# A sums stage with an attention beside it: nine more tiles ahead of TensorE's wait for the attention's weights

## The edit

TensorE's part of the attention gets `pause(9)` between the product of the convolution's shift and the wait for the attention's weights. ScalarE's first exponentials go from turn 31 to turn 40, and GpSimd's splitting of the head weights starts at tile 22 instead of 12.

```diff
-FILL_FROM, EXP_AT = 12, (31, 9)
+FILL_FROM, EXP_AT = 22, (40, 9)
...
                 yield from pause(3)
                 yield from conv_weights.shift_product(pe)
+                yield from pause(9)
                 pe.wait_ge(loaded, 96)
```

## The program it belongs to

```python
xn = _batchnorm(x, norm1_g, norm1_b)
msg = xn[edge_index[0]]
agg = jax.ops.segment_sum(msg, edge_index[1], num_segments=N)
...
q, k, v = (heads(h_dense, Wq), heads(h_dense, Wk), heads(h_dense, Wv))
...
qf = phi(q, True)                                   # exp(u - diag - max) / sqrt(M) + KEPS
kf = phi(k, False) * mask[:, None, :, None]
kv = jnp.einsum('bhnm,bhnd->bhmd', kf, vm)
z = 1.0 / (jnp.einsum('bhnm,bhm->bhn', qf, kf.sum(axis=2)) + KEPS)
attn = jnp.einsum('bhnm,bhmd->bhnd', qf, kv) * z[..., None]
attn = attn.transpose(0, 2, 1, 3).reshape(B, MAXN, D) @ Wo
h_attn = attn[batch, pos]
return _batchnorm(conv_out + h_attn + h, norm2_g, norm2_b)
```

## Where the time went without the edit

| | |
|---|---|
| time, median of 3 | 3833.98 us |
| profiled execution | 3832.15 us |
| span of its profile | 3830.5 us |
| TensorE / VectorE / GpSimd / ScalarE busy | 87% / 69% / 52% / 37% |
| first tile product of the stage | 1919.24 us |
| end of the last one | 2077.06 us |
| first transfer of the join behind it | 2080.99 us |

### Profiler output for the unedited kernel

One profiled execution on the slowest core, in us unless ns is written; L12 is line 12 of the kernel. 1 busy time (PEld: TensorE's weight loads), 2 busy tenths in 40 slices (PEclk: granted clock), 3 DMA queues, 4 the chain that ended last, 5 costly groups with the idle time before them and its releaser, 6 DMA issues. The chain is left out here.

```text
span 3830.5 us, 61755 instructions
## 1 busy us (share of the span) xinstructions
PE 3324.5 (87%) x15228; PEld 2487.9 (65%) x15228; DVE 2630.1 (69%) x5868; ACT 1406.4 (37%) x3144; POOL 2002.1 (52%) x2301
## 2 busy tenths in 40 slices
PE   6999999939999799999777999588796669975999
PEld 4888888826666577777523887577684137741777
DVE  5333333339999599999823998799343768853899
ACT  0111111108999566666533111355212112221222
POOL 1111111156666399999754776334574657754332
PEclk9999999969999899999888999677798989998999
DMA  3333333355555344444297666577452979978898
GB/s 115 119 116 116 116 116 116 116 159 151 162 161 163 119 139 144 143 142 142 90 286 255 210 217 195 188 256 251 124 169 82 315 268 305 309 278 308 273 295 266
DMA packets 400003, 717.77 MB, mean 187 GB/s; under 512 B 101226, under 2 KB 103833, under 8 KB 399770
## 3 DMA queue, kind: packets, MB, share of 16 engines
q1 hardware_dynamic: 333610, 524.76, 41.4%
q0 software_dynamic: 66288, 191.78, 16.5%
HBM read 421.49 MB, written 294.76 MB: 187 GB/s over the span
## 5 line engine op out<-in xcount | busy, mean ns | idle before, releaser
L445 DVE TENSOR_TENSOR sort_res<-sort_p_out,sort_bias 128x512 f32<-128x512 f32 x158 | 109.3, 692 | 390.2 <-PE sort_p_out L242 390.2
L242 PE MATMUL sort_p_out<-sort_w_lo,sort_xT_hi 128*128 128x512 f32 x948 | 371.1, 391 | 0.0
L242 PE MATMUL sort_p_out<-sort_w_hi,sort_xT_hi 128*128 128x512 f32 x948 | 370.6, 391 | 0.0
L548 POOL CAST sort_pos_i<-sort_rank 125x1 int32 (+1 forms) x80 | 17.0, 212 | 570.4 <-DVE sort_rank L434 513.6
L242 PE MATMUL sort_p_out<-sort_w_hi,sort_xT_lo 128*128 128x512 f32 x948 | 271.7, 408 | 0.0
L242 PEld LDWEIGHTS sort_p_out<-sort_w_lo,sort_xT_hi 128*128 128x128 f32 x948 | 178.2, 188 | 40.3
L242 PEld LDWEIGHTS sort_p_out<-sort_w_hi,sort_xT_hi 128*128 128x128 f32 x948 | 178.1, 188 | 39.8
L1903 POOL TENSOR_TENSOR heads_xt<-heads_xt,heads_shift_row 128x512 f32<-128x512 f32 x79 | 106.3, 1348 | 185.8 <-DMA heads_xt<-x 158.4
L520 ACT COPY sort_res<-sort_p_out 128x512 f32<-128x512 f32 x79 | 46.4, 587 | 415.1 <-PE sort_p_out L242 415.1
L242 PEld LDWEIGHTS sort_p_out<-sort_w_hi,sort_xT_lo 128*128 128x128 f32 x948 | 166.6, 189 | 26.4
L927 DVE COPY sums_res<-sums_p_sum 128x512 f32<-128x512 f32 x158 | 107.7, 690 | 90.4 <-DMA sums<-sums_res 61.7
(11 more groups left out here) (469 smaller groups left out, 10672.9 us busy)
## 6 DMA issues: line engine op xcount, KB each, us to landing
sums<-sums_res SPq DMA_DIRECT2D x237, 256.0 KB, 4.4
from_src<-sort_res SPq DMA_DIRECT2D x79, 256.0 KB, 2.0
from_dst<-sort_res SPq DMA_DIRECT2D x79, 256.0 KB, 2.6
from_x<-sort_res SPq DMA_DIRECT2D x79, 256.0 KB, 2.0
sums<-messages_res SPq DMA_DIRECT2D x79, 256.0 KB, 2.0
update_fx<-from_x SPq DMA_DIRECT2D x79, 256.0 KB, 2.6
x<-update_res SPq DMA_DIRECT2D x79, 256.0 KB, 3.8
conv_xt<-x SPq DMA_DIRECT2D x79, 256.0 KB, 3.0
```

The lines of the kernel that those rows point to most:

```text
L242: ins = nc.tensor.matmul(out, x_half[:, i, :], w_half[:, j, :], start=n == 0, stop=n == len(products) - 1)
L445: nc.vector.tensor_tensor(res[n][s % 2][:, :], p_out[n][:, :], bias[n][:, :], ALU.add)\
```

## Timing with the edit

The edit hardly moved the run time (+0.26%).

The changed kernel takes 3842.02 us (median of 8 runs, 3837.97 to 3848.2) against 3833.53 us for the kernel before (8 runs): ratio 1.0026, 95% interval 1.0015 to 1.0037. It is slower by 8.5 us between the medians, small but clear of the spread. The profiled execution has a span of 3840.8 us, 10.3 us more than before.

The account below looks back on a forecast made before the run. The prediction took ScalarE's wait for a tile store's landing to hold the stage at tile 6; VectorE's last piece, 9.6 to 11.6 us later against some 7 us of slack, adds about 3 us: 3836 us, range 3827 to 3844.

Parts of the forecast that it names:

- The mechanism: End of the sums stage: VectorE's head-weight reductions start when the later attention is done and use up some 7 us of slack.
- The forecast's own sum: End of the sums stage: VectorE ends at 2082.4 to 2084.4 us, next stage 2.4 to 4.4 us later; plus 3 us.
- the postponed wait is not the one that holds TensorE: Tile 6: TensorE stands 21.98 us through ScalarE's 24.6 us wait for a store's landing, before reaching the attention's weights wait.
- GpSimd's wait for the head weights goes, but gives nothing: GpSimd's 18.7 us wait goes, but its seven buffers are already filled and it can gather only after TensorE's tile 6.
- TensorE's own end stays near 2077 us: Nine tiles move from the stage's end to right after the pause, 11.6 us; TensorE still ends near 2077 us.
- how much later the attention ends: Nine moved tiles at 1.29 us each, 11.6 us, perhaps 2 us less for gathered tiles: VectorE's last piece 9.6 to 11.6 us later.
- The forecast's balance: Stage end: lateness of 9.6 to 11.6 us against VectorE's slack of some 7 us and about 1 us of barrier.
- the slack of some 7 us: VectorE's last piece ended at 2072.81 us, next stage's first transfer came at 2080.99: some 7 us behind stores and barrier.
- The rival named for a slower kernel: Nine tiles at half-clock pace, 1.9 us and more each; VectorE ends at 2091, kernel 3846 us; slower by over 0.3%: 0.06.

## Review

### Why the prediction was right on the time and short on the size

The forecast was 3836 us, within 0.3%, with a range of 3827 to 3844 us. The measured 3842.02 us is in the range, near its upper end, and 0.26% over before, with an interval (0.15 to 0.37%) that reaches past 0.3%. The mechanism was right; its size was too small. The forecast's own sum, plus 3 us, was called no change that counts; the measured loss is small, but clear of the spread.

**The main cause.** VectorE's head-weight reductions run behind the attention. They make its last piece 15.0 us long, and with the attention nine tiles later that piece is what ends the sums stage. It had slack before: VectorE was done at 2072.81 us while the next stage began at 2080.99, held by the last tile's store. Now it is done at 2088.69 us and the next stage begins 0.99 us later, at 2089.68. With only the reductions moved ahead of the attention's projections, the changed kernel took 3834.44 us against 3834.57 us for the kernel before (ratio 0.9999); the same move in the old order gave 1.0000. With the old order and 14.31 us more work on VectorE behind the reductions the kernel took 3843.41 us against 3835.57 us, ratio 1.0025. Both directions show it: the late attention costs nothing without the late reductions, and late VectorE work of about that length costs as much without the late attention.

**The step "the postponed wait is not the one that holds TensorE" held.** TensorE's idle time at tile 6 was 21.98 us before and 22.25 us after. ScalarE waited 24.6 and then 24.9 us for the landing of a tile's store; the wait that was put later, for the attention's weights, had never stopped TensorE. The forecast called the store "queued behind the weight loads". More exactly, SyncE issues all loads of the stage first, one by one, and this row of the kernel before shows its first tile store issued only at 1947.62 us, 26 us after ScalarE's first copy (1921.33 us):

```profile
1929.93 11.73 SPq L1305 DMA_DIRECT2D sums_heads_w_in<-in_L_gnn_Ws_dram  x8
1941.70 3.83 SPq L1308 DMA_DIRECT2D sums_a_dst<-in_L_gnn_a_w_dram  x8
...
1947.62 12.00 SPq L1481 DMA_DIRECT2D sums<-sums_res  x9
```

An order of SyncE's work with the stores earlier was not tried.

**The step "GpSimd's wait for the head weights goes, but gives nothing" held.** Its 18.7 us became 22.5 us for TensorE's tile 6. With GpSimd's splitting of the head weights alone moved from tile 12 to 22 the ratio was 1.0003 (0.9994 to 1.0013); with the late attention and the splitting left at tile 12 it was 1.0017 (1.0008 to 1.0026), so the loss is there without it.

**The step "TensorE's own end stays near 2077 us" held up to the clock.** The last tile's product ended 128.2 us behind the end of the pause at tile 6, against 125.5 us in the profile before and 128.4 us in a profile of the old order with the reductions put ahead.

**The step that fell short: how much later the attention ends.** The forecast took 9.6 to 11.6 us for the nine tiles that were moved: their pace at the old end of the stage, 1.29 us each (1.28 by its rows), less 2 us for tiles already gathered. The attention's last product came 15.87 us later between the two profiles. Of that, 12.94 us are the nine tiles, 1.44 us each. The first eight tiles behind the pause's end went at 1.12 us each, as hoped for gathered tiles; then ScalarE waited for stores of earlier tiles to land. From the timeline of the changed kernel (start, duration, instruction, idle time before and what ended it):

```profile
1965.62 0.59 ACT L1733 COPY sums_res<-sums_p_sum 128x512 f32<-128x512 f32 x1 [2.87 <-DMA sums<-sums_res]
...
1968.74 0.58 ACT L1733 COPY sums_res<-sums_p_sum 128x512 f32<-128x512 f32 x1 [1.63 <-DMA sums<-sums_res]
```

The other 2.93 us are a stretch at the lower clock, told below, which the profile of before happened to have in a short form. The forecast's balance, done again with the terms of these two profiles: 15.87 us later, less 7.19 us of slack (2080.99 less 0.99 for the barrier, less 2072.81), is 8.68 us; measured 8.69. Against a profile of the old order with the long stretch, that with the reductions put ahead, the attention's last product comes 13.04 us later (121.13 against 108.09 us behind the pause's end), and with the reductions back in their place VectorE would have 7.07 us of slack there (an estimate from these rows: the next stage at 132.31 us, less 0.99 for the barrier, 108.09 for the product, 1.16 from its start to VectorE's first copy and 15.00 for VectorE's piece). 13.04 less 7.07 is 5.97 us; the next stage came 5.98 us later (138.29 against 132.31 us). These are one profile of each. So the slack of some 7 us was sized rightly, and the term that was too small is the lateness: 13.0 us at the same clock in place of 9.6 to 11.6.

Where those 13 us arise is less sure. In the late attention with the splitting left at tile 12 the nine tiles took 10.5 us, 1.17 us each, inside the forecast; yet its attention's last product came 120.8 us behind the pause's end, hardly sooner. The total repeats, the split between the nine tiles and what follows does not.

**The rival named for a slower kernel** was the nine tiles at 1.9 us each, for 3846 us. It did not come: they took 1.44 us. VectorE's end, which it put at 2091 us, came at 2088.69 us, nearer to it than to the forecast's 2082.4 to 2084.4 us, but 2.93 us of that are the clock's and not the tiles'.

**How the loss grows.** It has a threshold. With four turns in place of nine the kernel took 3831.62 us against 3834.57 us, ratio 0.9997, and VectorE was done 3.1 us before the next stage began. Over all profiled kernels of this study the next stage began either 3.93 to 3.95 us behind the last tile's product or 0.99 to 1.00 us behind VectorE's end, whichever was later. In the changed kernel the first rule alone would give 2079.56 + 3.94 = 2083.50 us; the other 6.2 us are VectorE's. So in profiles with the same clock the price in this stage is near 6 us, which the interval of the measured ratio (5.8 to 14.2 us) holds at its lower end. What the whole program lost beyond that is not settled: the rest lies within what one profile differs from another.

### What to carry to other kernels

Before work is put later beside a loop, list what hangs behind its end on every engine and compare that tail with the slack at the stage's barrier; work that waits on nothing late, as weight reductions, belongs into an engine's idle time ahead. A wait that an engine passes without idle time gives nothing back when it is postponed: look at what ended the idle time, and at what that engine was waiting for in turn. A slack read from one profile is good to what such profiles differ by, here about 3 us.

### What the runs showed of the hardware that was not expected

**The same schedule with and without 3 us at the lower clock.** Behind the exponentials, after TensorE stood still for 0.65 and then 1.66 us, its granted clock fell to 0.50 of full speed, the 1.2 GHz level of its two, for a time that differed from profile to profile. Windows of 10 us, busy time of each engine, then the granted clock (PEclk), DMA share and GB/s; first the kernel before:

```profile
2025.00:2035.00 10.00, 9.97 (x42) 4.63 (x41) 1.86 (x3) 5.65 (x15) 6.62 (x7) 0.98 0.86 252
```

the old order with the reductions put ahead:

```profile
2025.00:2035.00 10.00, 9.99 (x27) 4.23 (x26) 2.51 (x3) 4.01 (x12) 3.78 (x4) 0.59 0.62 190
```

and the changed kernel:

```profile
2036.00:2046.00 10.00, 9.85 (x26) 4.43 (x26) 2.51 (x3) 4.09 (x12) 3.79 (x5) 0.54 0.60 196
```

Between the pause and the attention's last product lay 105.1 us in the kernel before and 108.1 us with the old order and the reductions put ahead, 3.0 us apart with the same order of TensorE's work. With the old order and the added reductions at VectorE's end, which up to that product is the kernel before, it was 108.0 us, and with only GpSimd's splitting moved to tile 22 it was 110.0 us. In the changed kernel it was 121.1 us, and 121.4 with its reductions put ahead. So the long stretch is not the change's doing. The Trainium skill, TensorE: Matmul & The Clock Gate, section "Part 1: The HAM clock gate (the "warmup" mystery)", says that the throttled state is the default and that activity releases it, and that at the start of sustained work the point of release varies by 500 ns either way from run to run. The two profiles of the old order, 0.98 and 0.59 over the same 10 us, show such a variation in mid-stage too, and a larger one, 3.0 us.

**Reductions beside GpSimd's splitting.** Put ahead, VectorE's products of two SBUF tensors ran beside GpSimd's fills, and four of the ten took three times as long. From the timeline of the changed kernel with the reductions put ahead:

```profile
1973.44 0.67 DVE L1335 TENSOR_TENSOR sums_part<-sums_heads_w_in,sums_a_dst 128x512 f32<-128x512 f32 x1
...
1978.88 2.06 DVE L1335 TENSOR_TENSOR sums_part<-sums_heads_w_in,sums_a_dst 128x512 f32<-128x512 f32 x1
1979.10 1.29 POOL L216 TENSOR_TENSOR heads_w_lo<-sums_heads_w_in,heads_w_hi 128x512 fp32r<-128x512 f32 x1
...
1980.86 0.67 DVE L1323 TENSOR_REDUCE heads_wa<-sums_part 128x8 f32<-128x512 f32 x1
```

The 1.39 us between 0.67 and 2.06 are near the length of the GpSimd subtraction beside it, 1.29 us, and each of the four long products ended 0.55 to 0.57 us behind the end of a subtraction. The one-input reductions took 0.67 us throughout; none of them met a subtraction here. In the old order with the reductions put ahead one began 0.34 us before a subtraction and still took 0.67 us. The long products cost nothing here: VectorE was done with the reductions at 1991.74 us and then still waited 5.5 us for the projections. The Trainium skill, SBUF — State Buffer, section "SBUF: two separate sides", tells of a port pair that VectorE and GpSimd share as an exclusive lock: an instruction of VectorE with two SBUF inputs and one of GpSimd that reads SBUF shut each other out for a whole instruction, and the one that starts first has the ports. The 2.06 us and the four ends agree with VectorE's product being shut out. Which of the two had the ports first these rows do not show: by the trace the product started 0.22 us ahead of the subtraction and was yet the one that took longer.
